# Four extra products after every query piece in the projection loop of an eight-core Perceiver layer

**Trace summary.** The page is one execution under the profiler, slowest core; times in us unless marked ns, Lnnn a source line. Parts: engine busy times, 40 slices in busy tenths (PEclk is TensorE's granted clock), DMA queues, the critical chain, the costliest instruction groups (busy, mean ns, idle before and its releaser), DMA issues.

```text
span 297.0 us, 2983 instructions; the slowest of 8 cores (295.9 to 297.5 us)
## 1 busy us (share of the span) xinstructions
PE 248.2 (84%) x1093; PEld 172.8 (58%) x1093; DVE 221.1 (74%) x207; ACT 204.1 (69%) x209; POOL 12.0 (4%) x31
## 2 busy tenths in 40 slices
PE   0006997699979999899997999979998879898994
PEld 0003443247758888678884787857855545556773
DVE  1334471469878987979678787886967999879995
ACT  2365844216788995968877759776686685869971
POOL 8300000021000000000000000000000000000000
PEclk9999999989999999999999999999999999999999
DMA  7999999999999999999999999999999999999941
GB/s 187 294 333 337 351 331 345 332 346 342 336 341 341 327 349 330 339 337 344 327 346 343 335 348 334 348 341 314 334 348 345 343 312 328 329 352 339 349 163 35
DMA packets 13718, 95.45 MB, mean 321 GB/s; under 512 B 1720, under 2 KB 1864, under 8 KB 2312
## 3 DMA queue, kind: packets, MB, share of 16 engines
q1 hardware_dynamic: 13488, 95.23, 95.2%
q10 hardware_dynamic: 152, 0.02, 0.0%
q0 software_dynamic: 64, 0.01, 0.0%
HBM read 95.00 MB, written 0.26 MB: 321 GB/s over the span
## 4 chain that ended last, share of the span: by engine, by line
DMA 38%; PE 31%; DVE 18%; ACT 10%; issue 2%; SPq 0%; DVEq 0%; ACTq 0%
DMA raw<-ctx_pieces 13%; DMA raw<-ow_pieces 13%; DVE w L629 13%; DMA raw<-qkv_pieces 12%; PE ps L927 11%; PE ps L932 6%; ACT w L353 5%; PE ps L959 5%; ACT ctx_space L335 2%; PE ps L854 2%; PE ps L840 2%; PE ps L846 1%; DVE aw L636 1%; PE ps L895 1%; ACT xn L485 1%
## 5 line engine op out<-in xcount | busy, mean ns | idle before, releaser
L629 DVE TENSOR_TENSOR w<-raw,w 128x2048 fp32r<-128x2048 f32 (+1 forms) x72 | 159.5, 2229 | 29.1 <-ACT w L353 28.7
L353 ACT ACTIVATE w<-raw 128x2048 fp32r<-128x2048 f32 (+1 forms) x72 | 133.7, 1867 | 28.5 <-DMA raw<-qkv_pieces 17.0
L927 PE MATMUL ps<-w,xT 128*128 128x512 f32 x256 | 66.3, 400 | 0.0
L959 PE MATMUL ps<-w,xT 128*128 128x512 f32 x192 | 51.9, 406 | 8.3 <-DVE w L629 6.6
L927 PEld LDWEIGHTS ps<-w,xT 128*128 128x128 f32 x256 | 48.6, 195 | 9.6 <-issue 0.9
L959 PEld LDWEIGHTS ps<-w,xT 128*128 128x128 f32 x192 | 33.8, 188 | 21.6 <-DVE w L629 12.6
L959 PE MATMUL ps<-w,att 128*128 128x512 f32 x120 | 33.0, 410 | 6.7 <-DVE w L629 6.3
L932 PE MATMUL ps<-w,xT 128*128 128x512 f32 x128 | 35.9, 402 | 0.4
L335 ACT ACTIVATE ctx_space<-raw,quant,inv_s 128x2048 uint8<-128x2048 f32 x8 | 16.8, 2098 | 25.7 <-DMA raw<-ctx_pieces 22.6
L959 PEld LDWEIGHTS ps<-w,att 128*128 128x128 f32 x120 | 21.0, 188 | 19.5 <-DVE w L629 12.5
L932 PEld LDWEIGHTS ps<-w,xT 128*128 128x128 f32 x128 | 24.1, 195 | 8.0 <-DVE w L629 3.7
(11 more groups left out here) (141 smaller groups left out, 194.7 us busy)
## 6 DMA issues: line engine op xcount, KB each, us to landing
raw<-qkv_pieces SPq DMA_DIRECT2D x48, 1024.0 KB, 17.0
raw<-ctx_pieces SPq DMA_DIRECT2D x16, 1024.0 KB, 17.3
raw<-ow_pieces SPq DMA_DIRECT2D x16, 1024.0 KB, 12.1
raw<-base_pieces SPq DMA_DIRECT2D x8, 1024.0 KB, 12.4
ctx_space<-aw_pieces SPq DMA_DIRECT2D x2, 544.0 KB, 8.0
x<-x_in SPq DMA_DIRECT2D x1, 1024.0 KB, 7.2
ctx_space<-expert_b_in SPq DMA_DIRECT2D x1, 512.0 KB, 9.3
out<-x SPq DMA_DIRECT2D x1, 128.0 KB, 2.3
```

The lines of the kernel that those rows point to most:

```text
L353: act.activation(w[:, i % SLOTS, 0, part], raw[:, slot, part], ACT.Copy).then_inc(w_hi_ready, 1)
L629: dve.tensor_tensor(w[:, i % SLOTS, 1, part], raw[:, slot, part], w[:, i % SLOTS, 0, part].bitcast(fp32), ALU.subtract).then_inc(w_ready, 1)
L927: pe.matmul(rows, lhs(j * KP + k, part), w[:, slot, 0, columns(k)], start=j == 0 and k == 0 and part == 0, stop=False)
L959: ins = pe.matmul(ps[:, BANK[s, c], :], lhs(j * KP + k), w[:, i % SLOTS, part, columns(k)], start=opens and k == 0, stop=closes and k == K ...
```

**Old kernel.**

- time, median of 3: 300.68 us (299.8 to 300.69)
- the profiled execution, slowest core: 297.5 us; page of a core of 297.0 us
- PE busy / DVE / ACT on the page: 84% / 74% / 69%
- share of the transfers of weights and context (q1): 95.2% of 16 engines' span
- granted TensorE clock, median of each die: 0.999 and 0.999

**Task.**

```python
# x: (2, 128, 2048), ctx_4096: (2, 2048, 2048); fake_quant rounds to 8-bit levels
x = x + fake_quant(layernorm(x)) @ fake_quant(ctx_4096)

h = layernorm(x)                                   # attention, 32 heads of 64
q, k, v = split(h @ qkvw + qkvb)                   # qkvw: (2048, 6144)
x = x + softmax(q @ k.T / 8) @ v @ ow + ob         # ow: (2048, 2048)

h = layernorm(x)                                   # 8 low-rank experts, top 2 routed
x = x + h @ W_base.T + b_base + routed_lora(h)
```

**Patch.** After the eight products of a query piece, and after the signal that frees its `w` slot, TensorE runs four more 128x512 products of rows of `xT` with columns of `xT`. They go to the PSUM bank of the coming value chunk, which that chunk's first product overwrites. Ahead of the first piece of a chunk, TensorE waits until this bank has been emptied of the previous group's values.

```diff
@@ -1092,6 +1092,10 @@
                     three_products(i, all_x, ps[:, BANK[s, c], :])
                 elif s == "q":
                     own_tokens(i, own_x, last=PIECES - 1)
+                    if j == 0:
+                        bank_free("v", c)
+
+                    keep_warm(4, BANK["v", c], own_x(j * KP), xT[:, 0:2, :, :].rearrange("p k t h -> p (k t h)"))
                 elif s == "o":
                     if j == PIECES - 1 or c == CH - 1:
                         pe.wait_ge(att_ready, GROUPS)
```

**Predicted.** The prediction took transfers to bound the projection, with only transfer delays on the path: 300.7 + 0 to 1 us. It forecast 301.1 us, range 299.7 to 304.8 (faster 0.08, the same 0.50, slower 0.42).

**Outcome.** The edit cost 2.2% of the run time.

The change took 306.64 us (median of 4, 305.25 to 308.39) beside 300.24 us for the kernel before, a ratio of 1.022 with a 95% interval of 1.016 to 1.028. Two later jobs, on two different chips (which chip the first job had is not recorded, so one of these may be the same), found the same program not slower: 300.70 us at a ratio of 0.9996 (0.9979 to 1.0014), and 300.88 us at 0.9997 (0.9964 to 1.003). To read these numbers one has to know that the granted TensorE clock fell in each of the first four executions, on both dies (means of 0.92 to 0.96 per core), while elsewhere it fell in one of 20 executions of the changed kernel (308.85 us) and in two of 69 of the kernel before (305.29 and 306.44 us).

What follows compares the result with a forecast made beforehand.

Steps and rivals of the forecast that it cites:

- already 1.00, so there is no clock to win: Projection stage: the granted TensorE clock is 1.00 in the profile, so the change can gain nothing from the clock.
- costed every product at 0.234 us: Projection on TensorE: 64 added products at 0.234 us make 15.0 us; a group's 144 make 33.7 us.
- 3.3 us of attention: Small attention products of each group on TensorE, estimated from the same trace and added to 33.7 us.
- the 37.9 us that it gave the transfers: Projection transfers: a 1.049 MB piece every 3.16 us, so a group of twelve pieces every 37.9 us.
- The rival that it named: Projection: TensorE becomes the pace, ScalarE splits later, transfers start later; a third of 15.0 us shows, 305.7 us; slower 0.42.
- The lag is absorbed: Query pieces: some 0.6 us carries into the values; four w and seven raw slots absorb it, later stages work it off.
- 37.0 us a group: Projection: TensorE's need per group with the extra products, barely fitting within the transfers' 37.9 us.
- The 24.5 us that it took for idle time of TensorE: Query pieces and output projection: TensorE idle for VectorE's low half, 24.5 us over 28 waits, up to 1.6 us each.
- TensorE's free time: After the projection: TensorE is busy for only 15.84 of 20 us, so a lag reaching that stage is worked off.

**Why the prediction was wrong, and where it was right.**

**The main cause.** The 306.64 us come from a granted TensorE clock that fell from 1.00 to 0.81 in stretches, with means of 0.92 to 0.96 per core, while TensorE had the extra products to do. The work of these products alone, at the full clock, costs no time that shows. At the fallen clock eight products take 2.10 us instead of 1.87, and a group of twelve pieces 40.7 to 41.1 us instead of 37.5. That is slower than its weights can arrive. Two runs show it. The identical kernel in two later jobs on two chips took 300.70 and 300.88 us with its clock at 0.99 to 1.00 (in 19 of 20 executions), level with the kernel before (ratios 0.9996 and 0.9997). And a kernel with eight products of zeros in place of the four real ones, whose clock stayed at 0.99 to 1.00, reached the same pace of 40.6 us a group and took 308.82 us. The fallen clock costs time without the extra products too, though less: in the two executions of the kernel before in which it fell, cores at 0.90 had spans of 298.4 and 300.0 us and cores at 0.83 to 0.86 had 301.4 to 303.8 us, while in the one such execution of the changed kernel in a later job two cores at 0.90 had 306.5 and 307.0 us. These are three single executions, known by spans and clocks alone.

**The step that failed.** The prediction read the clock as "already 1.00, so there is no clock to win" and costed every product at 0.234 us. It did not ask whether the clock could be lost. At 0.2625 us a product (2.10 us for eight) its own sum gives 144 x 0.2625 = 37.8 us for the products of a group, and with the 3.3 us of attention 41.1 us, against the 37.9 us that it gave the transfers. The measured pace is 40.7 to 41.1 us. That the two meet so closely is in part luck, as the clock was at 0.81 for most of a group but not for all of it (a mean of 0.86 to 0.89). The rival that it named, TensorE as the pace at a third of 15.0 us and 305.7 us, came close in time by luck: it put the loss down to too much work. Four products of zeros refute that at the full clock: 15.0 us of the same work, 300.42 us.

**The lag is absorbed while the clock holds: right, but not for want of a lag.** The forecast of 301.1 us is what the later jobs measured, and its reason was only half right. The prediction gave TensorE 37.0 us a group against 37.9 us of the transfers. With the clock at 1.00 the group measured 37.5 us. The transfers averaged 338 GB/s from 70 to 230 us in the kernel before on core 5, which by 12.58 MB a group is 37.2 us; the prediction's 37.9 us came from two slower stretches. So there was no reserve, and TensorE did fall behind: with the extra products at the full clock it began its last low-half product of the projection 5.5 to 6.4 us later on core 5 than in the kernel before (219.2 and 220.1 beside 213.7 us). The raw slots and the output projection hid it. The median time from the issue of a weight piece to its landing was 16.9 us in the kernel before and 14.2 and 12.7 us with the extra products, and transfers that are issued that early can be issued later without a loss of rate (332 to 343 GB/s from 110 to 230 us). The statistics behind the output projection then began at 264.5 and 262.7 us beside 263.6 us: the lag was worked off there, as the prediction said. One reading was off without harm to its sum. The 24.5 us that it took for idle time of TensorE are waits of the weight loads, which overlap products; the products themselves waited 12.7 us for VectorE on the same core 0.

```profile
PE ps L959 <- DVE w L629: 12.7, 17, 1.1
```

**How the fallen clock reached the end.** The prediction's way to the other side was that TensorE becomes the pace, ScalarE splits later and transfers start later. With the fallen clock TensorE did become the pace. On core 5 ScalarE and VectorE waited for no weight piece at all, where ScalarE alone waited 31.2 us for those of the projection and the output projection in the kernel before. The raw slots came free later from group to group: the median time from issue to landing fell from 13.2 us (issues from 70 to 110 us) to 11.3 and 8.5 us (110 to 150 and 150 to 190 us). At the full clock it stayed level over these stretches, at 14.0 to 14.6 us in one job and at 12.5 to 12.7 us in the other. That is why the transfers held 339 to 340 GB/s until 150 us and lost 20 to 32 GB/s from then on. The longer wait of ScalarE before it stores the keys did not cost the time: it was 13.6 us here and 11.5 us at the full clock, where nothing was lost.

The last low-half product of the projection began 17.5 us later than in the kernel before (231.2 beside 213.7 us), and the statistics behind the output projection began 10.4 us later (263.57 and 274.01 us on the two chains):

```profile
263.57 0.70 DVE stats L695
```

```profile
274.01 0.70 DVE stats L695
```

So the output projection worked off 7.1 us of the lag and no more, and the other 10.4 us are the growth of this core's span. With eight products of zeros at the full clock 18.8 us of lag left 10.3 us in the same way. The prediction judged that stage by TensorE's free time (busy for 15.84 of 20 us). What limited it from 244 us on, by the chain of core 5, was VectorE, which writes the low halves. In the kernel before it was busy for 8.08 and 8.07 of 10 us in the two windows below; in the changed kernel it had no free time left (the third busy time of a row):

```profile
250.00:260.00 10.00, 10.00 (x33) 5.55 (x32) 9.90 (x8) 9.73 (x7) 0.00 (x0) 0.89 1.00 349
260.00:270.00 10.00, 9.55 (x39) 6.52 (x38) 10.00 (x7) 4.75 (x6) 0.00 (x0) 1.00 1.00 326
```

**What stays open.** Why the clock fell in every execution of the first job is not settled, nor whether that was a matter of the chip or of its state at the time. The four executions of the kernel before that stand beside it took 299.75 to 300.69 us, with a clock of 0.99 to 1.00 in the profile, which would point to the change if they had the same chip; that is not recorded. And on die 1 the first fall, seen on all four cores by 78 to 80 us, precedes the first extra product there, at 81.9 us, so the extra products of that execution cannot have caused it. Later the clock fell in one of 20 executions of the changed kernel and in two of 69 of the kernel before, which is too few to tell them apart. But for that one execution the clock stayed up in the later jobs, with four real products, two, or four of zeros, so no pair of runs shows whether the data or the missing pauses matter.

The Trainium skill, "TensorE: Matmul & The Clock Gate", section "Seeing it yourself", describes a peak-current limiter that takes the whole die to 13/16 of the clock when its cores run dense matmuls. The trace agrees with the level, 0.81. It does not agree that a die falls as one: on die 0 cores 2 and 3 fell within 90 to 100 us, cores 0 and 1 within 104 to 108 us. Nor does it agree that dense work on all cores brings this about each time: in the changed kernel of a later job TensorE was busy for 39.7 of 40 us at 1.00. The same section says that operands of zeros do not trip the limiter. No run here tests that, since the zeros were only 16 of the 144 products of a group, and beside them the same kernel with real data tripped it in one execution of 20.

**What to carry to other kernels.**

A granted clock of 1.00 in a profile is not a constant of the sum. Where a change fills the last pauses of TensorE, work the sum out a second time with products at the fallen clock (here 0.2625 instead of 0.234 us) and see whether the engine is still faster than what feeds it. Extra products in the waits cost nothing while the slots and the stages behind can take up the lag, here some 6 us at the full clock, but they spend a reserve that a fallen clock draws on as well. Which engine will work a lag off has to be asked of every engine in the later stage: here VectorE, and not TensorE, stood on the chain while the 7.1 us were worked off. And a loss that comes with a fallen clock is measured again at another time and on another chip, and with more work at the full clock, before it is put down to the work.

**What the runs showed of the hardware that was not expected.**

The same program took 306.64 us in one job and 300.70 and 300.88 us in two others, beside a kernel before that took 300.2 to 300.6 us in all three. The clock does not fall once and stay: on core 5 it went from 1.00 to 0.81 at 76 to 78 us, was back at 1.00 from 88 to 92 us and at 0.81 again from 94 us. It falls by pairs of cores more than by dies: in the four stretches of 40 us from 70 to 230 us cores 0 and 1 had 0.98 and 0.99, then 0.87, 0.86 and 0.93; cores 2 and 3 had 0.94, 0.92, 0.98 and 0.88, alike in each. At a clock of 0.81 the products of this kernel are 12% longer (2.10 against 1.87 us), not 23% as 1/0.81 would give, so at the full clock their spacing is not set by the array's clock alone. No run isolates what else sets it.
